# The output-projection store is issued by ScalarE instead of SyncE

**Profiler page.** One profiled execution on the slowest core, in us unless ns is written; L12 is line 12 of the kernel. 1 busy time (PEld: TensorE's weight loads), 2 busy tenths in 40 slices (PEclk: granted clock), 3 DMA queues, 4 the chain that ended last, 5 costly groups with the idle time before them and its releaser, 6 DMA issues.

```text
span 4629.2 us, 56730 instructions; the slowest of 8 cores (4571.1 to 4629.2 us)
## 1 busy us (share of the span) xinstructions
PE 3813.6 (82%) x20244; PEld 1875.3 (41%) x20244; DVE 1037.9 (22%) x1830; ACT 863.8 (19%) x1511; POOL 392.1 (8%) x738
## 2 busy tenths in 40 slices
PE   3476676676778759999798999988999988999987
PEld 1234335435436524444343444333444433444433
DVE  3346345336435201110101111012111011111011
ACT  2226326416516200100001001000100000010000
POOL 0000000000000000000220000220000121000122
PEclk8697899899999979999899999999999989999999
DMA  4441253453353573333654332655333455343254
GB/s 120 94 84 37 65 98 83 97 95 84 84 111 72 103 226 152 152 151 115 199 155 171 146 146 109 218 162 184 146 146 146 141 187 175 143 161 153 89 161 142
DMA packets 153068, 613.83 MB, mean 133 GB/s; under 512 B 17376, under 2 KB 33760, under 8 KB 119264
## 3 DMA queue, kind: packets, MB, share of 16 engines
q0 software_dynamic: 106720, 499.23, 36.2%
q1 hardware_dynamic: 46080, 110.97, 7.1%
HBM read 455.02 MB, written 50.33 MB: 109 GB/s over the span
## 4 chain that ended last, share of the span: by engine, by line
PE 70%; DMA 10%; ACT 7%; DVE 6%; issue 5%; DVEq 0%; ACTq 0%; SPq 0%; POOL 0%; POOLq 0%; PEldq 0%
PE gu L1020 19%; PE gu L1033 19%; PE dnp L1082 9%; PE gu L1082 9%; PE pj L536 5%; PE wop L748 3%; DMA s_scr<-srow 3%; DMA wd<-wd 3%; ACT p L638 2%; DMA wkv<-wv 2%; PE pj L455 2%; ACT pt L673 2%; PE pj L501 2%; PE ptp L662 1%; ACT xn L361 1%
## 5 line engine op out<-in xcount | busy, mean ns | idle before, releaser
L1020 PE MATMUL gu<-xnT,wg 128*128 128x512 bf16 x4096 | 936.7, 382 | 107.1 <-DVE fuse L1044 42.4
L1033 PE MATMUL gu<-xnT,wu 128*128 128x512 bf16 x4096 | 925.8, 379 | 0.0
L1020 PEld LDWEIGHTS gu<-xnT,wg 128*128 128x128 bf16 x4096 | 398.5, 98 | 614.4 <-issue 153.4
L1082 PE MATMUL dnp<-wd,fuse 128*128 128x512 bf16 x2048 | 539.7, 386 | 73.0 <-DMA wd<-wd 38.7
L1033 PEld LDWEIGHTS gu<-xnT,wu 128*128 128x128 bf16 x4096 | 400.8, 98 | 483.2
L1082 PE MATMUL gu<-wd,fuse 128*128 128x512 bf16 x2048 | 539.6, 386 | 38.4 <-DVE epi L1095 38.4
L1044 DVE SCALAR_TENSOR_TENSOR fuse<-gu,suc,fuse 128x512 bf16<-128x512 f32 x256 | 192.2, 751 | 1628.5 <-ACT fuse L1038 1626.9
L1038 ACT ACTIVATE fuse<-gu,sgc 128x512 bf16<-128x512 f32 x256 | 175.9, 687 | 1615.1 <-PE gu L1033 1613.7
L934 POOL DMA_DIRECT2D wd<-wd x512 | 270.1, 528 | 976.5 <-PE gu L1082 952.0
L1082 PEld LDWEIGHTS dnp<-wd,fuse 128*128 128x128 bf16 x2048 | 200.8, 99 | 332.2 <-issue 106.0
L1082 PEld LDWEIGHTS gu<-wd,fuse 128*128 128x128 bf16 x2048 | 202.7, 99 | 293.0 <-issue 58.8
(11 more groups left out here) (80 smaller groups left out, 2192.2 us busy)
## 6 DMA issues: line engine op xcount, KB each, us to landing
wg<-wg POOLq DMA_DIRECT2D x64, 2048.0 KB, 7.5
wu<-wu POOLq DMA_DIRECT2D x64, 2048.0 KB, 11.9
wd<-wd POOLq DMA_DIRECT2D x512, 256.0 KB, 2.7
wqs<-wq POOLq DMA_DIRECT2D x32, 1024.0 KB, 9.3
wos<-wo POOLq DMA_DIRECT2D x32, 1024.0 KB, 9.7
x<-x SPq DMA_DIRECT2D x28, 1024.0 KB, 7.4
s_scr<-srow SPq DMA_DIRECT2D x128, 128.0 KB, 2.2
srl<-s_scr SPq DMA_DIRECT2D x64, 256.0 KB, 3.8
```

The costliest lines, as they stand in the source:

```text
L1020: P.op("tensor", lambda t, gps=gps, sl=sl, i=i, k=k: t.matmul(gps[:], wg_sl[sl % 2][:, k, 128 * (i % 4):128 * (i % 4 + 1)], xnT_sl[:, k, : ...
L1033: P.op("tensor", lambda t, ups=ups, sl=sl, i=i, k=k: t.matmul(ups[:], wu_sl[sl % 2][:, k, 128 * (i % 4):128 * (i % 4 + 1)], xnT_sl[:, k, : ...
L1082: tt.matmul(B8[b8][:], fuse[:, i, 128 * t:128 * (t + 1)], wd_sl[st % 4][:, 512 * dsl:512 * (dsl + 1)], start=(i == 0), stop=(i == 63)),
```

**Starting point.**

| what | us |
|---|---|
| time, median of 3 runs (lowest to highest) | 4724.1 (4650.9 to 5276.06) |
| the profiled execution's own time | 4630.98 |
| its span on the slowest core | 4629.2 |
| TensorE matmul busy in the span | 3813.6 (82%) |
| first stretch of attention with output projection, 654 to 888 us | 234.0, ScalarE busy 140.48 |
| second stretch, 1030 to 1244 us | 214.0, ScalarE busy 138.08 |
| third stretch (no norms woven in), 1378 to 1552 us | 174.0, ScalarE busy 117.89 |
| the drain, 1552 to 1677 us | 125.0, TensorE busy 74.79 |
| from there to the first feed-forward copies, 1677 to 1712 us | 35.0 |
| the feed-forward stage, 1712 us to the end | 2917.0, TensorE busy 2690.71 |

**Computes.**

```python
xn = _layernorm(x, axis=-1)
# attention: rms norm, q/k/v projections, rotary, window of 512, softmax
scores = jnp.einsum('bhnqd,bhnkd->bhnqk', qb, kb) * scale
attn = jax.nn.softmax(scores, axis=-1)          # after the band mask
out = jnp.einsum('bhnqk,bhnkd->bhnqd', attn, vb)
s = out.reshape(B, S, H * HD) @ wo
# feed-forward
gate = jax.nn.silu(_qmatmul(xn, w_gate, s_gate))
up = _qmatmul(xn, w_up, s_up)
g = _silu(_qmatmul(gate * up, w_down, s_down))
return x + s * g
```

**Change tried.** The store of each output-projection tile is issued from ScalarE's program instead of SyncE's. Its waits, its buffers and its place in the order of emission are the same; there are 128 such stores, 96 in the three attention stretches and 32 in the drain.

```diff
-                    P.op("sync", lambda s, b=b, j=j, t128=t128, par=par: s.dma_start(
+                    P.op("scalar", lambda s, b=b, j=j, t128=t128, par=par: s.dma_start(
                         out=s_dram[512 * b + 128 * t128:512 * b + 128 * (t128 + 1),
                                    256 * j:256 * (j + 1)], in_=srow[par][:]),
                         waits=evd, incs=[(d_ssp[par], 16)])
```

**Effect.** Run time went up by 1.7%.

With the change the kernel takes 1.0173 times as long as before, 95% interval 1.0087 to 1.0259, or about 80 us on 4650.9. The profiled execution took 4686.85 us; it had been 4630.98.

The account below looks back on a forecast made before the run. Prediction: no single engine is full up to the drain's end; TensorE, VectorE and ScalarE wait for each other in turn. 29 - 6 - 5 + 2 = plus 20 us on 4650.9 gives 4671 us, range 4610 to 4750.

Parts of the forecast that it names:

- the price and the share of it that shows: Attention stretches: issues and waits in ScalarE's program cost 48 us in all, some 60% of it exposed, plus 29 us.
- later idle time: Attention stretches, even tiles: the exponential moves back by about 1.7 us, most of which idle time after it should absorb.
- ScalarE's busy share of 60 to 68%: Three attention stretches: no single engine is full, so time added to ScalarE's order is only partly exposed.
- What was given back at the feed-forward stage: Start of feed-forward: the 16.6 us wait for xnT goes, the scales then bound the start, minus 6 us.
- Stores no longer behind loads of x on one ring: Stores no longer queue behind loads of x on the DMA queue they shared, minus 5 us.
- The drain: plus 2 us forecast: Drain: its 79.2 us of waits for stores stay; the early xnT load may add a few us, plus 2 us.
- The strongest case for the other side: Issues hide in ScalarE's idle time and a third of the drain's 79.2 us of waits goes, about 4615 us.

Follow-up runs that it names:

- odd ones alone: The change with only the stores of odd tiles (copied by ScalarE) and the drain's issued by ScalarE, even ones back on SyncE: three stretches 637.9 us, one time 4631.98 us.
- even ones alone: The change with only the stores of even tiles (copied by VectorE) and the drain's issued by ScalarE: three stretches 671.2 us on cores 0 to 3, before 618.2.

**Why the prediction was wrong.**

**The main cause.** ScalarE runs its instructions in order, and it is part of the attention loop. A store that it issues holds the next exponential back, for 0.33 us by the issue and, where VectorE made the copy, until that copy is over. The three attention stretches with output projection took 74.2 us more, of some 70 to 80 in all. With only the wait put into ScalarE's order and every store in these stretches left on SyncE they took 36.3 us more; with a stand-in for wait and issue (a copy of 0.31 us that waits for the same copy) and no store moved, 78.0 us more. With the 96 stores still on ScalarE, but each issued one tile later, the third stretch lost nothing (173.6 us, 172.9 before). TensorE's clock may have added to the loss: it waited longer for the exponential (110.2 us in all, before 52.4), and its mean granted clock in the three stretches went from 0.92, 0.94 and 0.99 to 0.88, 0.89 and 0.95. For the third stretch that is some 5 of 26.1 us, an estimate from cores that ran this stretch of one kernel at different clocks; for the other two its share is open.

**The forecast.** Plus 20 us, 4671 us, with 4610 to 4750 as the range. The measured ratio of 1.0173 (1.0087 to 1.0259) gives some plus 80 us, and even its lower bound, plus 40, is twice the forecast. The direction was right.

**The step that failed: the price and the share of it that shows.** The prediction took 0.3 us for an odd tile and 0.7 us for an even one, 48 us in all, and counted 60% of it as exposed, 29 us. The mechanism, the exponential that sits behind VectorE's copy, was the right one; the term was mis-sized, 29 us where 74.2 were measured. The runs gave 0.40 us for an odd tile (odd ones alone: plus 19.0 us over 48 tiles) and 1.10 us for an even one (even ones alone: plus 53.0 us), and these are times that show in the stretches' length, where the prediction's 60% make 0.18 and 0.42 us. Why it was too low:

- The prediction saw the exponential move by about 1.7 us and had "later idle time" absorb most of it. It moved by 2.04 us (from 1.09 to 3.13 us after the first of the 16 matmuls). The idle time was real, but it was not at the place that mattered: behind the exponential stands the copy of the transposes, also on ScalarE, which moved by 1.32 us, and the next transposes and values wait for that. Only the first part of the shift was free, the part before the point where ScalarE was needed again.
- ScalarE's busy share of 60 to 68% was read as slack that an added piece may fall into. In a loop where three engines wait for each other in turn, an engine can be a third idle and have no slack at the point where the piece is put. The share of ScalarE's idle time said nothing; the position did. With the same 96 issues one tile later, where ScalarE's own copy was running and the wait was over, the third stretch took 173.6 us, against 199.0 with the change and 172.9 before.
- TensorE's clock was no term of the sum. With only the wait added (a no-operation at each store's place), cores that kept 0.99 or more in the third stretch took 184.1 us and those at 0.96 to 0.97 took 187.0 to 188.0, so where the clock falls with an added wait, the stretch grows by more than it does without.

**What was given back at the feed-forward stage: 6 us forecast, 3.2 us measured.** The reason was right: the 16.6 us wait for `xnT` went, and the scales, behind the last store, became the bound; TensorE now stops for 23.8 us (before, 3.8) ahead of its third gate tile on the core looked at. The gain may be less than that: the drain and this part together went from 156.6 to 155.6 us.

**Stores no longer behind loads of x on one ring: minus 5 us forecast, nothing seen.** The median landing was 2.2 us before and 2.3 us after. The Trainium skill, "DMA: Bandwidth & Descriptors", section "Issuing engines are not separate DMA queues", says that starting DMAs from several engines saves only the sequencer's time of starting them. The landing times agree with it, and here the saving was SyncE's, which had the time, and the cost was ScalarE's, which had not.

**The drain: plus 2 us forecast, plus 0.5 measured.** Its waits for stores stayed, 79.2 us before and 82.8 after on the slowest core of each. ScalarE has next to nothing else to do there, so the same order costs little. In three other kernels whose drain's stores were issued by ScalarE too the drain took 125.3, 126.0 and 128.3 us, where it took 122.7 before and 123.2 with the change, so the forecast's 2 us can't be told from the scatter. The strongest case for the other side, that a third of these waits would go, did not come about.

**What to carry to other kernels.**

A DMA issue with a wait in it is an instruction of the engine that issues it: before moving one, look for the next thing that this engine owes to others, and price the move by how late that becomes, not by the engine's idle share. Issue from an engine outside the loop, or, if it must be one inside, at a place where the data is already there and the engine is at work or about to wait anyway; then check that the buffer still comes free in time. Where a cost is thought to be partly hidden, follow the moved piece through one period of the loop: here a tile came every 5.2 us, and ScalarE's next duty behind the exponential, the copy of the transposes, began 2.89 us after the first of an even tile's matmuls with only 0.92 us of idle time ahead of it, so a delay of the exponential by 1.7 us could not vanish. And look whether TensorE's granted clock falls with the added waits.

**What the runs showed of the hardware.**

An issue on ScalarE whose wait is already met runs beside ScalarE's data work: it began at 1459.75 us, 0.07 us after a 0.70 us copy had begun, and the third stretch with 32 such issues was 0.7 us longer than before. The same issue placed behind a wait that was not met cost 0.40 us where the wait was for ScalarE's own copy. The Trainium skill, "PSUM — Partial Sum Buffer", section "Engine vs sequencer instructions", tells instructions of the engine's datapath from those that its sequencer carries out alone, with the no-operation as an example of these, and calls ScalarE's queue strictly first in, first out. The timelines agree with both, if an issue is taken as one of the sequencer's: it overlapped work that had been started, and nothing behind a waiting one was started.

A no-operation with an unmet wait is just as binding: 96 of them, with no work in them, lengthened the stretches by 36.3 us.

The granted clock moved with TensorE's waits. With the same matmuls in the third stretch it was 0.99 before, 0.95 with the change, where TensorE waited 31.6 us for the exponential instead of 5.3 (the slowest core of each), and 0.99 again with the stores issued a tile later (clocks are medians of the eight cores).
